# Attention's relu and mask fused into one VectorE operation, its normalisations and mask bound made on ScalarE, with new orders on three engines

### What is the reference?

```python
def sparse_norm(scores, nbias):
    t = jax.nn.relu(scores + nbias[0])
    t = t * t
    return t / (t.sum(-1, keepdims=True) + IEPS)
...
rq = (iQ @ Wq.T).reshape(b, q, H, ADIM)
kv = (iK @ Wkv.T).reshape(b, s, 2, H, ADIM)
rk, rv = (kv[:, :, 0], kv[:, :, 1])
scores = jnp.einsum('bqhd,bshd->bhqs', rq, rk) / sqrt(ADIM)
scores = jnp.where(mask[:, None, :, :], jnp.float32(-1e+32), scores)
attn = sparse_norm(scores, nbias)
o = jnp.einsum('bhqs,bshd->bqhd', attn, rv).reshape(b, q, H * ADIM)
return o @ Wo.T
...
x = x + _L0_xattn_ref(_layernorm(x, axis=-1), ctx_1024, mask_BxSxS2_bk0, ...)
x = x + _L0_ffn_ref(_layernorm(x, axis=-1), ...)
```

### What does the change do?

- VectorE reads the scores from PSUM and makes max and min in one operation, max(scores, -nbias) and then min with `bound`; the square on ScalarE adds nbias. The scale moves into the copies of the queries.
- ScalarE makes both normalisations, as scale times x plus a shift, and `bound`, in two operations. GpSimd makes the shift in two more small operations at each inverse standard deviation.
- In ScalarE's body, `tokens_high` stands ahead of `expert_high` and chunk 1, `square(i, 2)` ahead of the two `xn2t_out`, and the second `expert_high` behind `v_out(n, 0)` in place of ahead of `square(i, 3)`. In GpSimd's body, `inverse_std` of the second normalisation stands ahead of `expert_low`, and the second `expert_low` between `output_low` of chunks 2 and 3. In VectorE's, both `tokens_low` stand ahead of chunk 1.

Declarations, constants, the start and the end of the loop are cut from the diff.

```diff
             nc.gpsimd.memset(minus_half[:], -0.5).then_inc(consts_made, 1)
             nc.gpsimd.memset(ones[:], 1.0).then_inc(consts_made, 1)
             nc.gpsimd.memset(eps[:], LN_EPS).then_inc(consts_made, 1)
+            nc.gpsimd.memset(biggest[:], big).then_inc(consts_made, 1)
+            nc.gpsimd.memset(zeros[:], 0.0).then_inc(consts_made, 1)
             pool.wait_ge(zeroed, 1)
             nc.gpsimd.affine_select(out=ident[:], in_=ident[:], compare_op=ALU.not_equal, fill=1.0, base=0,
                                     pattern=[[-1, P]], channel_multiplier=1).then_inc(ident_ready, 1)
-            pool.wait_ge(consts_made, 3)
-
-            def inverse_std(which, n, var, eps_ready, done):
+            pool.wait_ge(consts_made, 5)
+
+            def inverse_std(which, n, var, eps_ready, done, shift_done):
 
                 at_least(pool, var, ST * (n + 1))
                 nc.gpsimd.tensor_tensor(var_eps[:, which, :], mean_var[:, which, :, 1], eps[:],
                                         ALU.add).then_inc(eps_ready, 1)
-                at_least(pool, eps_ready, n + 1)
+                nc.gpsimd.tensor_tensor(minus_mean[:, which, :], zeros[:], mean_var[:, which, :, 0],
+                                        ALU.subtract).then_inc(eps_ready, 1)
+                at_least(pool, eps_ready, 2 * (n + 1))
                 nc.gpsimd.tensor_tensor(rstd[:, which, :], var_eps[:, which, :], minus_half[:], ALU.pow).then_inc(done, 1)
+                at_least(pool, done, n + 1)
+                nc.gpsimd.tensor_tensor(shift[:, which, :], minus_mean[:, which, :], rstd[:, which, :],
+                                        ALU.mult).then_inc(shift_done, 1)
 
             def context_low(n):
                 at_least(pool, ctx_high, n + 1)
...
             def body(i, back=True, next1=True, next2=True):
                 if next1:
                     context_low(i + 1)
+                if back:
+                    inverse_std(1, i - 1, var2, eps2, rstd2, shift2)
                 expert_low(nth_half(i))
-                if back:
-                    inverse_std(1, i - 1, var2, eps2, rstd2)
                 output_low(i, 0)
+                if next2:
+                    inverse_std(0, i + 2, var1, eps1, rstd1, shift1)
                 output_low(i, 1)
-                if next2:
-                    inverse_std(0, i + 2, var1, eps1, rstd1)
+                output_low(i, 2)
                 expert_low(nth_half(i) + 1)
-                output_low(i, 2)
                 output_low(i, 3)
                 for n in range(2, len(halves(i))):
                     expert_low(nth_half(i) + n)
 
             context_low(0)
-            inverse_std(0, 0, var1, eps1, rstd1)
-            inverse_std(0, 1, var1, eps1, rstd1)
+            inverse_std(0, 0, var1, eps1, rstd1, shift1)
+            inverse_std(0, 1, var1, eps1, rstd1, shift1)
             body(0, back=False)
             body(1)
             with pool.Fori(2, B - 2) as i:
                 body(i)
             body(B - 2, next2=False)
             body(B - 1, next1=False, next2=False)
-            inverse_std(1, B - 1, var2, eps2, rstd2)
+            inverse_std(1, B - 1, var2, eps2, rstd2, shift2)
             for nth in range(nth_half(B), nth_half(HEADS)):
                 expert_low(nth)
...
             def scores(i, c):
                 at_least(pe, q_ready, 2 * i + c // 2 + 1)
                 at_least(pe, k_ready, 2 * i + c // 2 + 1)
-                at_least(pe, positive, 8 * i + 2 * c)
+                at_least(pe, masked, 8 * i + 2 * c)
                 for st in range(ST):
                     tile = slice(st * P, (st + 1) * P)
                     for k, (left, right) in enumerate(((0, 0), (0, 1), (1, 0))):
...
                 at_least(act, v_done, ST * n)
                 copy(ctx_t[:, 0, :, :], ctx_in[:]).then_inc(ctx_high, 1)
 
+            def normalise(dst, src, which, n, shift_done, done):
+                at_least(act, shift_done, n + 1)
+                for t in range(ST):
+                    nc.scalar.activation(dst[:, t, :], src[:, t, :], ACT.Identity, bias=shift[:, which, t:t + 1],
+                                         scale=rstd[:, which, t:t + 1]).then_inc(done, 1)
+
+            def normalise1(n):
+                at_least(act, xn_turned, ST * n)
+                normalise(xn, x_in, 0, n, shift1, xn_ready)
+
+            def normalise2(j):
+                at_least(act, xn2_kept, 16 * j)
+                normalise(xn2, x1, 1, j, shift2, xn2_ready)
+
+            def make_bound(i):
+
+                at_least(act, mask_loaded, 16 * (i + 1))
+                at_least(act, masked, 8 * i)
+                nc.scalar.activation(bound[:], mask[:], ACT.Identity, bias=biggest[:, 0:1], scale=-big).then_inc(open_ready, 1)
+                at_least(act, open_ready, i + 1)
+                nc.scalar.activation(bound[:], bound[:], ACT.Identity, bias=minus_nbias[:, 0:1]).then_inc(bound_ready, 1)
+
             def tokens_high(n, t):
                 at_least(act, xn_turned, ST * n + t + 1)
                 at_least(act, q_done, 2 * n)
...
             def queries_high(n, u):
                 at_least(act, q_done, 2 * n + u + 1)
                 at_least(act, scores_ready, 4 * (n - 1) + 2 * (u + 1))
-                copy(q_t[:, 0, 2 * u:2 * u + 2, :],
-                     psum[:, (2, 0)[u], :].rearrange("p (c s) -> p c s", c=2)).then_inc(q_high, 1)
+                nc.scalar.activation(q_t[:, 0, 2 * u:2 * u + 2, :],
+                                     psum[:, (2, 0)[u], :].rearrange("p (c s) -> p c s", c=2), ACT.Copy,
+                                     scale=scale).then_inc(q_high, 1)
 
             def keys_high(n, u):
                 at_least(act, k_done, 2 * n + u + 1)
                 at_least(act, scores_ready, 4 * (n - 1) + 2 * (u + 1))
                 copy(k_t[:, 0, 2 * u:2 * u + 2, :], psum[:, 1, :].rearrange("p (c s) -> p c s", c=2)).then_inc(k_high, 1)
 
-            def relu(i, c):
-
-                at_least(act, av_ready, 4 * i + c - 1)
-                at_least(act, scores_ready, 4 * i + c + 1)
-                for st in range(ST):
-                    nc.scalar.activation(probs[:, c % 2, st, :, :], sc[:, :, st, :], ACT.Relu,
-                                         bias=nbias[:, 0:1], scale=scale).then_inc(positive, 1)
-
             def square(i, c):
                 for st in range(ST):
                     at_least(act, masked, 8 * i + 2 * c + st + 1)
                     x = probs[:, c % 2, st, :, :].rearrange("p h s -> p (h s)")
-                    nc.scalar.activation(x, x, ACT.Square).then_inc(probs_ready, 1)
+                    nc.scalar.activation(x, x, ACT.Square, bias=nbias[:, 0:1]).then_inc(probs_ready, 1)
 
             def v_out(n, t):
                 at_least(act, v_done, ST * n + t + 1)
...
                 at_least(act, part_stored, 32 * nth)
                 copy(part_high[:], part[:]).then_inc(part_high_ready, 1)
 
-            def body(i, back=True, more=True):
+            def body(i, back=True, more=True, more2=True):
                 j, n = i - 1, i + 1
-                relu(i, 0)
                 if more:
                     context_high(n)
                 square(i, 0)
+                if more:
+                    tokens_high(n, 0)
+                    tokens_high(n, 1)
                 expert_high(nth_half(i))
-                if more:
-                    tokens_high(n, 0)
-                relu(i, 1)
-                if more:
-                    tokens_high(n, 1)
                 square(i, 1)
+                if back:
+                    normalise2(j)
                 if more:
                     keys_high(n, 0)
                     queries_high(n, 0)
                 output_high(i, 0)
-                relu(i, 2)
+                square(i, 2)
                 if back:
                     xn2t_out(j, 0)
                     xn2t_out(j, 1)
-                square(i, 2)
                 output_high(i, 1)
                 if back:
                     gate_out(j)
-                relu(i, 3)
-                expert_high(nth_half(i) + 1)
                 square(i, 3)
                 if more:
                     queries_high(n, 1)
+                    if more2:
+                        normalise1(n + 1)
+                    make_bound(n)
                 output_high(i, 2)
                 if more:
                     keys_high(n, 1)
                     v_out(n, 0)
+                expert_high(nth_half(i) + 1)
                 output_high(i, 3)
                 if more:
                     v_out(n, 1)
...
                     at_least(dve, o_done, ST * j + t + 1)
                     nc.vector.tensor_tensor(x1[:, t, :], psum[:, t, :], x_res[:, t, :], ALU.add).then_inc(x1_ready, 1)
                 at_least(dve, x1_ready, ST * (j + 1))
+                at_least(dve, shift2, j)
                 moments(x1, 1, j, stats2, var2)
 
-            def normalise2(j):
-                at_least(dve, xn2_kept, 16 * j)
```

(81 more changed lines are left out.)

### Where does the old version spend its time?

The page is one execution under the profiler, slowest core; times in us unless marked ns, Lnnn a source line. Parts: engine busy times, 40 slices in busy tenths (PEclk is TensorE's granted clock), DMA queues, the critical chain, the costliest instruction groups (busy, mean ns, idle before and its releaser), DMA issues. The chain is left out here.

```text
span 1891.6 us, 38571 instructions
## 1 busy us (share of the span) xinstructions
PE 1664.1 (88%) x11908; PEld 1388.2 (73%) x11909; DVE 1141.7 (60%) x1797; ACT 681.1 (36%) x1068; POOL 710.8 (38%) x891
## 2 busy tenths in 40 slices
PE   5889999999899995588948999999999999979992
PEld 4667777777777773477937888888888888868881
DVE  4777777777776765799723444444444444436785
ACT  4556666666655654201102222222222222221110
POOL 1444433344333433069312222222222222217776
PEclk9998999999999996689969999999999999999996
DMA  4465555545554455512134554565555555539987
GB/s 174 170 215 184 194 196 198 179 171 187 177 200 168 157 190 199 196 59 76 56 122 162 178 176 174 178 226 190 175 175 172 178 177 209 203 107 318 318 269 216
DMA packets 104522, 343.84 MB, mean 182 GB/s; under 512 B 12544, under 2 KB 14592, under 8 KB 99072
## 3 DMA queue, kind: packets, MB, share of 16 engines
q1 hardware_dynamic: 77216, 211.87, 31.6%
q0 software_dynamic: 27232, 131.09, 20.6%
HBM read 610.30 MB, written 132.12 MB: 392 GB/s over the span
## 5 line engine op out<-in xcount | busy, mean ns | idle before, releaser
L63 PE MATMUL up_ps<-expert_weights,rows_t 128*128 x1728 | 435.3, 401 | 11.0 <-DMA expert_weights<-weights_low 11.0
L63 PEld LDWEIGHTS up_ps<-expert_weights,rows_t 128*128 128x128 f32 x1728 | 316.7, 190 | 72.7 <-issue 11.4
L723 DVE TENSOR_TENSOR probs<-probs,bound 128x1024 f32<-128x1024 f32 x128 | 189.4, 1520 | 93.5 <-ACT probs L545 93.5
L1364 POOL DMA_INDIRECT rows<-xn_rows,token_of_place x144 | 145.5, 1010 | 223.1 <-PE rows_ps L1400 195.6
L1516 DVE TENSOR_TENSOR hidden<-up_ps,silu_g 128x256 f32<-128x256 f32 x144 | 61.2, 425 | 276.3 <-ACT silu_g L1486 276.3
L63 PE MATMUL down_ps<-expert_weights,hidden_t 128*128 x864 | 219.9, 390 | 1.0 <-DVE hidden_t L1520 1.0
L63 PEld LDWEIGHTS down_ps<-expert_weights,hidden_t 128*128 128x128 f32 x864 | 162.1, 188 | 34.9 <-issue 1.3
L1601 POOL DMA_INDIRECT picked_rows<-sorted_y,place_of x128 | 146.7, 1146 | 71.7 <-issue 38.4
L1486 ACT ACTIVATE silu_g<-up_ps 128x256 f32<-128x256 f32 x144 | 55.4, 385 | 324.9 <-PE up_ps L63 324.9
L296 POOL TENSOR_TENSOR expert_part_low<-expert_part,expert_part_high 128x1536 fp32r<-128x1536 f32 x36 | 142.4, 3955 | 69.9 <-ACT expert_part_high L579 69.9
L1476 ACT CAST rows_t<-rows_ps 128x512 fp32r<-128x512 f32 x144 | 84.6, 587 | 226.1 <-PE rows_ps L1400 226.1
(11 more groups left out here) (188 smaller groups left out, 2710.2 us busy)
## 6 DMA issues: line engine op xcount, KB each, us to landing
expert_weights<-weights_high POOLq DMA_DIRECT2D x144, 1536.0 KB
expert_weights<-weights_low POOLq DMA_DIRECT2D x144, 1536.0 KB
sorted_y<-result SPq DMA_DIRECT2D x144, 256.0 KB, 2.0
expert_part<-in_w_experts SPq DMA_DIRECT2D x36, 768.0 KB, 6.5
weights_high<-expert_part_high SPq DMA_DIRECT2D x36, 768.0 KB, 3.3
weights_low<-expert_part_low SPq DMA_DIRECT2D x36, 768.0 KB, 4.0
ctx_in<-in_ctx_t SPq DMA_DIRECT2D x16, 512.0 KB, 4.0
x_in<-in_x SPq DMA_DIRECT2D x16, 512.0 KB, 6.0
```

The source lines that it names most:

```text
L63: instruction = nc.tensor.matmul(out, left, right, start=(first and n == 0 and k == 0), stop=(last and n == len(pairs) - 1 and k == 2))
L723: nc.vector.tensor_tensor(x, x, bound[:, st:st + 1, :].to_broadcast([P, 4, S]), ALU.min).then_inc(masked, 1)
L1364: pool.indirect_dma_start(rows[:, b % 4, :], None, xn2_rows, bass.IndirectOffsetOnAxis(ap=plan["token"][:, b:b + 1], axis=0), bounds_check ...
```

### How long did it take before?

| what | value |
|---|---|
| time, median of 3 runs | 1885.41 us (1884.49 to 1886.89) |
| the profiled execution: its own time, its span | 1893.24 us, 1891.6 us |
| mean granted TensorE clock | 0.934 |
| busy over the span: TensorE, VectorE, ScalarE, GpSimd | 88%, 60%, 36%, 38% |
| busy in 350 to 500 us (attention): TensorE, VectorE, ScalarE, GpSimd | 138.49, 109.33, 93.92, 60.77 us of 150 |
| one batch in the middle: first scores begin at | 353.89 us, and those of the next batch at 396.19 us |
| one relu on ScalarE, 300 to 700 us (two to a chunk) | 1113 ns |
| one minimum with the bound on VectorE (two to a chunk) | 1432 ns |
| one square on ScalarE (two to a chunk) | 1063 ns |
| one normalisation of 128x512 on VectorE (four to a batch) | 540 to 544 ns |

### What did the forecast say?

TensorE was taken as the bound in attention, busy 138.49 of 150 us. About 60 us for the gate plus 50 for the output projection, less 10 for the clock, gave about 1985 us, range 1940 to 2010.

### What happened to the run time?

Change in run time: +7.5%.

The changed kernel takes 2031.49 us (2029.09 to 2032.63) against 1886.15 us before, 145 us more. The ratio on record is 1.0755 (95% interval 1.073 to 1.0779); the quotient of the two medians, 1.0771, lies in that interval.

What follows compares the result with a forecast made beforehand.

Steps and rivals of the forecast that it cites:

- The cause, new orders and not moved work: Attention: long work now ahead of two small results TensorE needs costs 110 us; moved work alone saves only waits it ends.
- The gate, forecast to start 4.0 us later: Gate matmuls: transposed copies behind chunk 2's squares end at 380.4, not 376.43; 4.0 us in 15 batches, about 60 us.
- The output projection, forecast to start 3.3 us later: Chunk 3's low part, behind the second weight half, comes 3.3 us later in each of 15 batches, about 50 us.
- The granted clock, forecast to give back 10 us because TensorE rests more: TensorE in attention: more rest was to bring a higher granted clock, so 10 us came off the sum.
- The other side: Attention: VectorE's chain earlier, GpSimd's half in time; waits of 1.49 and some 0.7 us go, 1852 us; chance of faster 0.05.
- The normalisations on ScalarE, forecast to matter only by the waits they end: Attention: normalisations leave VectorE, which does not bound the stage; worth only the TensorE waits they end, no separate size.

### Why the direction was right and the size too small

The change made the kernel 145 us slower (1886.15 to 2031.49 us) because two of its new orders put long work ahead of small results that TensorE waits for, and because the matmuls behind such a wait run at a lower granted clock. On ScalarE the squares of chunk 2 now stand ahead of the two transposed copies that the gate needs; on GpSimd the low part of the second weight half stands ahead of that of chunk 3, which the output projection needs. Over attention the idle time of TensorE grew by 75 us and its busy time, for the same matmuls, by 65 us.

**The cause, new orders and not moved work: right.** With only the orders moved in the kernel before (the second weight half on ScalarE too), and relu, normalisations and bound left where they were, the kernel took 2032.12 us, as long as the whole change. With the whole change kept and only the squares and GpSimd's weight half put back, it took 1881.77 us, 0.5% faster than the kernel before. So the rest of the change costs nothing in sum. It holds the fused operation (1277 ns from PSUM against 1520 ns for the minimum alone, means over the kernel), an emptier ScalarE and other new orders; which of them brings the small gain was not tested.

**The gate, forecast to start 4.0 us later: right, a little too much.** The transposed copies now stand behind the squares of chunk 2. From the scores of chunk 1 to the gate it was 15.52 us (360.96 to 376.48) and became 18.58 (427.31 to 445.89), so 3.06 us later in this batch; the wait grew from 1.49 to 4.70 us. The estimate began VectorE's part of chunk 2 14.6 us behind the scores of chunk 1; it began after 13.91. With the copies alone put back ahead of the squares the kernel took 1916.7 us.

**The output projection, forecast to start 3.3 us later: right.** It waits 2.91 us where it did not wait before, since the weight half's low part took 3.47 us, at the short end of the 3.5 to 4.8 us that was allowed. With chunk 3 alone put back ahead of it on GpSimd the kernel took 1973.88 us.

**The granted clock, forecast to give back 10 us because TensorE rests more: wrong, in sign and in size.** This is the step that failed: the term stood in the sum as -10 us with no row to show it, no run shows such a return, and what the runs showed in its place is 65 us more busy time. The two waits, sized at 7.3 us a batch and 110 us in all, grew by 6.1 us a batch in the middle, and all idle time of attention by 75 us, so their error went the other way and hid part of it; with the waits at 110 and the clock at 65 the sum would have been 2060 us, outside the range as well. Behind the gate's wait the granted clock averages 0.59 over 9.36 us, the gate's matmuls take 3.60 us instead of 1.96, and the output projection behind the other wait takes 7.33 instead of 5.79. At these two places it is the idle time that lowers the clock: with the waits filled by 29 matmuls a batch that nothing reads, the changed kernel took 1961.38 us instead of 2031.49, with the projection at 5.89 us and the gate at 1.96. More work made it 70 us faster, close to the 65 us of longer busy time. The Trainium skill, "TensorE: Matmul & The Clock Gate", Part 1, says: "the default state is throttled, and activity releases the throttle"; by that rule rest costs speed and never buys it, and these traces agree. The idle time is not all: with the transposed copies put back ahead of the squares, the scores behind the gate ran at 1.65 or 1.66 us in six batches though they had waited only 0.66 us. What else decides it stays open.

The trace of the kernel before held the warning. Behind its own gate wait of 1.49 us the scores took 1.65 us in one batch in the middle, where those of the other chunks took 0.98, and the queries' projection 3.84 us where the other half took 3.09. With that wait filled by 5 matmuls that nothing reads the kernel before took 1872.58 us, 0.9% faster. Each new wait should have been priced with the slow matmuls behind it.

**The other side, that VectorE's chain runs earlier, GpSimd's half ends in time, and the waits end: not so.** VectorE came to chunk 2 only 0.7 us earlier than counted (after 13.91 us, not 14.6) and without idle time ahead of it, and ScalarE waited 2.90 us for it before the squares; GpSimd's half kept chunk 3 waiting. With both orders put back the waits of 1.49 us for the gate and 0.7 us for the tokens do end: a batch in the middle takes 40.83 us against 43.18 in the kernel before. In 15 batches that would be 35 us, near the 33 that this side counted, but the kernel gained only 7.5 us. In its first and last batches ScalarE stands up to 10.46 us at the load of a third weight half, behind the second half that the change moved late; between batch 3 and the last 29.0 us were gained, but 10.3 us were lost ahead of them and 8.9 us in the last. That this order is what loses them is read from the trace; no run undid it.

**The normalisations on ScalarE, forecast to matter only by the waits they end: nothing speaks against it.** One takes 800 ns on ScalarE, against 540 on VectorE. The Trainium skill, "ScalarE: Activation LUTs", "What ACT_TABLE_LOAD costs", gives 186 ns + 0.833 ns for each element of a row and about 93 ns for each operand of one value per partition; for 512 elements and two such operands that makes an estimate of 799 ns, and the trace agrees. No run moved the normalisations alone.

### What carries over to other kernels?

When an engine that is nearly always busy gets a new order ahead of it, follow each small result that it needs to the queue where it is made, and add up what now stands ahead of it there; here 2 us of squares and 5 us of a weight half cost 145 us. Price a new wait of TensorE as its length plus the slow matmuls behind it (here 75 us and 65 us): look in the old trace at how the same matmuls run behind an existing wait and elsewhere. Where a short wait cannot be removed, matmuls that nothing reads can pay for themselves (0.9% in the kernel before). Ask also what each moved piece does in the first and last batches, whose work differs: the waits there, which the trace puts at a third weight half, took back 19 of the 29 us that the middle had gained.

### What did the hardware show beyond the expected?

- A wait of only 1.49 us is followed by slow matmuls: in the stretch of 7.52 us behind it the granted clock was 0.77 in one batch of the kernel before (1.00 in the 6 us from 370 to 376 us, just ahead of the gate). Of 12 batches with that wait, the scores took 1.25 to 1.66 us in ten and 0.98 or 0.99 in two.
- The effect of one wait is uneven. With the gate's wait gone and the projection's of 2.9 us kept, the projection behind it took 5.9 us in five of the 12 middle batches and 7.2 to 7.4 in seven. The losses do not add either: the order of the copies put back alone returned 115 us, that of chunk 3 alone 58, and both 150.
- Behind a filled wait the clock still fell in every other batch: with the waits of the changed kernel filled, the scores behind the gate took 1.36 us in one and not 0.98, and the granted clock over the 7.32 us from the gate on was 0.77. The gate's 16 matmuls, which run between the fill and the scores, have 16 columns each; whether that is the reason no run shows.
